# The shared expert spread over all sixteen loop bodies, and sums of result rows between its units at the end

**Profile.** How to read it: one execution, slowest core, us unless ns; L and a number is a source line. 1 busy time by engine, 2 the same in 40 slices (tenths; PEclk the granted TensorE clock), 3 DMA queues, 4 the chain that set the end, 5 groups by cost and what they waited for, 6 DMA issues and landing times.

```text
span 1145.5 us, 26191 instructions
## 1 busy us (share of the span) xinstructions
PE 975.9 (85%) x6592; PEld 741.5 (65%) x6593; DVE 740.7 (65%) x2510; ACT 688.6 (60%) x2341; POOL 681.1 (59%) x947
## 2 busy tenths in 40 slices
PE   4888888888888888888868999999999998998860
PEld 2776777677777777776645777777777665664540
DVE  4687888888788888877753444444444444442577
ACT  3777788888788888877622444444454655562110
POOL 1266677676677776766563665656666777776000
PEclk9998999999999999989868999999999999999895
DMA  6410011110110111103013232333323333331659
GB/s 165 168 35 31 31 36 36 34 39 31 33 39 31 39 33 33 39 31 132 30 59 96 77 83 79 81 79 80 80 79 79 97 98 100 100 100 36 213 177 317
DMA packets 90275, 90.37 MB, mean 79 GB/s; under 512 B 21277, under 2 KB 71562, under 8 KB 89860
## 3 DMA queue, kind: packets, MB, share of 16 engines
q1 hardware_dynamic: 72452, 55.34, 17.4%
q0 software_dynamic: 17792, 34.67, 9.3%
HBM read 49.72 MB, written 42.31 MB: 80 GB/s over the span
## 4 chain that ended last, share of the span: by engine, by line
PE 75%; DVE 8%; issue 6%; DMA 5%; POOL 3%; ACT 1%; SPq 0%; POOLq 0%; DVEq 0%; ACTq 0%
PE ps L1078 11%; PE ps L949 10%; PE ps L1089 9%; PE ps L926 6%; DVE kvbd L690 4%; PE ps L974 4%; PE ps L1115 3%; PE ps L964 3%; PE ps L1099 3%; PE ps L1105 3%; PE ps L1073 3%; PE ps L1083 3%; PE ps L1042 2%; DMA w_gu<-y_rows 2%; PE ps L954 2%
## 5 line engine op out<-in xcount | busy, mean ns | idle before, releaser
L449 POOL DMA_INDIRECT y_rows<-y_sb,xin x288 | 283.0, 983 | 157.1 <-DVE y_sb L853 82.9
L431 POOL DMA_INDIRECT x_rows<-payload,slot x256 | 251.4, 982 | 147.8 <-DVE slot L772 85.5
L847 DVE TENSOR_TENSOR h<-sg,ps 128x128 f32<-128x128 f32 x288 | 82.7, 287 | 196.5 <-ACT sg L585 196.5
L1078 PE MATMUL ps<-w_gu,xT 128*128 x576 | 176.0, 388 | 18.3 <-issue 18.3
L1089 PEld LDWEIGHTS ps<-w_dn,hT 128*128 128x128 f32 x576 | 94.1, 188 | 103.8 <-ACT hT L590 68.2
L949 PE MATMUL ps<-vt,pT 128*128 128x108 f32 x1024 | 149.7, 293 | 0.0
L590 ACT COPY hT<-ps 128x128 f32<-128x128 f32 x288 | 76.7, 266 | 110.7 <-PE ps L1083 109.1
L949 PEld LDWEIGHTS ps<-vt,pT 128*128 128x128 f32 x1024 | 134.8, 205 | 11.4 <-issue 11.1
L585 ACT ACTIVATE sg<-ps 128x128 f32<-128x128 f32 x288 | 80.6, 280 | 88.2 <-PE ps L1078 66.3
L1089 PE MATMUL ps<-w_dn,hT 128*128 x576 | 129.1, 306 | 5.0 <-DVE y_sb L853 2.1
L475 ACT ACTIVATE prob<-prob 128x616 f32<-128x616 f32 x128 | 91.6, 717 | 53.4 <-DVE prob L721 53.1
(11 more groups left out here) (137 smaller groups left out, 2048.3 us busy)
## 6 DMA issues: line engine op xcount, KB each, us to landing
xin<-x_rows SPq DMA_DIRECT2D x288, 65.0 KB, 1.8
w_gu<-y_rows SPq DMA_DIRECT2D x16, 1024.0 KB, 8.2
y_rows<-y_sb,xin POOLq DMA_INDIRECT x288, 2.3
w_gu<-in_gu SPq DMA_DIRECT2D x2, 2048.0 KB, 9.9
x_rows<-payload,slot POOLq DMA_INDIRECT x256, 2.5
out<-x_all SPq DMA_DIRECT2D x16, 256.0 KB, 5.5
w_dn<-in_dn SPq DMA_DIRECT2D x1, 2048.0 KB, 9.0
ctx_sb<-in_ctxT SPq DMA_DIRECT2D x64, 29.2 KB
```

Source lines behind the costliest of these rows:

```text
L431: nc.gpsimd.indirect_dma_start(x_rows, bass.IndirectOffsetOnAxis(ap=slot[:, v, k:k + 1], axis=0), payload[:, v, k, :], None).then_inc(sent ...
L449: nc.gpsimd.indirect_dma_start(y_rows, bass.IndirectOffsetOnAxis(ap=xin[:, u, D:D + 1].bitcast(U32), axis=0), y_sb[:, u, :], None, bounds_ ...
L1078: after(nc.tensor.matmul(ps_gu[u % 2][:, 0:2 * H], xT[:, u % 2, :], w_gu[:, bass.ds(e * (2 * H), 2 * H)], start=True, stop=True), xT_d, n, ...
```

**Starting point.**

| what | before |
|---|---|
| PE, PEld, DVE, ACT, POOL busy | 85%, 65%, 65%, 60%, 59% of the span |
| PE, stretch 760 to 790 us (units in the body) | 29.10 us busy of 30 |
| PE, stretch 980 to 1000 us (no units) | 17.80 us busy of 20 |
| POOL, the same two stretches | 18.29 us of 30, 15.43 us of 20 |
| a scatter on POOL (L449) | 0.98 us, and 0.30 us to the next |
| the last scatter begins; the first loads of y_rows are issued | 1053.22; 1055.43 us |
| a unit on VectorE (L781) | 0.69 us |
| memory traffic in the last two fortieths of the span | 177 and 317 GB/s |

**Computes.**

```python
def ffn(x, ...):                       # x: [64, 128, 128], flat: [8192, 128]
    scores = softmax(flat @ router_w.T + router_bias)
    topk_scores, topk_idx = top_k(scores, 4)
    topk_scores = topk_scores / clip(topk_scores.sum(-1), 1e-12)
    h = silu(einsum('nd,ehd->neh', flat, gate_w)) * einsum('nd,ehd->neh', flat, up_w)
    expert_out = einsum('neh,edh->ned', h, down_w)
    sel = take_along_axis(expert_out, topk_idx[:, :, None], axis=1)
    out = (sel * topk_scores[:, :, None]).sum(axis=1)
    # the shared expert, 512 wide
    out = out + silu(flat @ sgate_w.T) * (flat @ sup_w.T) @ sdown_w.T
    return out
x = x + tanh(g_xattn) * attention(layernorm(x), ctx)
x = x + tanh(g_ffn) * ffn(layernorm(x), ...)
```

**Modification.** MID falls from 9 to 8, and each of the 16 bodies does two units of the shared expert, behind tiles 6 and 14: an even body the first half of chunk c, an odd one the second half. The Fori loop now holds two bodies. Behind the loop are six chunks instead of five; from their fifth unit on, VectorE does one combine after a unit, as long as the chunk to be summed lies ahead of the current one, and the rest at the end. The 64 units, 288 tiles and 16 combines stay. (TensorE's own code for the units behind the loop is unchanged but for its count.)

```diff
--- before.py
+++ after.py
@@ -34,7 +34,7 @@
 TOKENS = B * T
 CHUNKS = B // 4
 EARLY = 2
-MID = 9
+MID = 8
 ROW = D + 2
 STRIDE = TOKENS + 128
 DUMMY = E * STRIDE
@@ -47,7 +47,7 @@
 TW = EAT + U3 + 2
 EHALF = 12
 PER = 2
-UNIT_AT = (1, 6, 10, 14)
+UNIT_AT = (6, 14)
 PADS_SP = 20
 NOWHERE = 1 << 20
 
@@ -258,14 +258,15 @@
             count = n[u // len(places) + 2]
             return ins._wait_ge(places[u % len(places)], count)
 
-        def bodies(eng, body):
-
-            body(0, shared=True, first=True)
-            with eng.Fori(1, MID) as j:
-                body(j, shared=True)
-            with eng.Fori(MID, TG - 1) as j:
-                body(j, shared=False)
-            body(TG - 1, shared=False, last=True)
+        def bodies(body, fori):
+
+            body(0, 0, 0, first=True)
+            body(1, 0, 1)
+            with fori(1, MID - 1) as c:
+                body(2 * c, c, 0)
+                body(2 * c + 1, c, 1)
+            body(TG - 2, MID - 1, 0)
+            body(TG - 1, MID - 1, 1, last=True)
 
         def numbers(eng, numbers_sb, at, n, top):
 
@@ -595,7 +596,7 @@
                 need(act, hs_d, unit - 1)
                 nc.scalar.activation(ssg[:, k % 2, :], ps_g[:, :], ACT.Silu).then_inc(ssg_d, 1)
 
-            def body(j, shared, first=False, last=False):
+            def body(j, c, half, first=False, last=False):
                 n = counts(act, j, U3 // PER + 1)
                 for u in range(U3):
                     silu(n, u)
@@ -603,12 +604,12 @@
                         h_turned(n, u - 1)
                     if not (last and u >= U3 - 2):
                         evac(n, u + 2)
-                    if shared and u in UNIT_AT:
-                        mixed_silu(j, UNIT_AT.index(u))
+                    if u in UNIT_AT:
+                        mixed_silu(c, 2 * half + UNIT_AT.index(u))
 
             for u in range(2):
                 evac(counts(act, 0, 1), u)
-            bodies(act, body)
+            bodies(body, act.Fori)
             h_turned(counts(act, TG - 1, U3 // PER), U3 - 1)
 
 
@@ -867,18 +868,18 @@
                 nc.vector.scalar_tensor_tensor(out=xs, in0=ps_y[:, :], scalar=tg[:, 1:2], in1=xs,
                                                op0=ALU.mult, op1=ALU.add).then_inc(take_d, 4)
 
-            def body(j, shared, first=False, last=False):
+            def body(j, c, half, first=False, last=False):
                 n = counts(dve, j, U3 // PER)
                 for u in range(U3):
                     hidden(n, u)
                     if not (first and u < 2):
                         result(n, u - 2)
-                    if shared and u - 2 in UNIT_AT:
-                        mixed_hidden(j, UNIT_AT.index(u - 2))
-                if shared:
-                    mixed_take(j)
-
-            bodies(dve, body)
+                    if u - 2 in UNIT_AT:
+                        mixed_hidden(c, 2 * half + UNIT_AT.index(u - 2))
+                if half:
+                    mixed_take(c)
+
+            bodies(body, dve.Fori)
             for u in range(2):
                 result(counts(dve, TG), u - 2)
 
@@ -894,14 +895,16 @@
                     nc.vector.tensor_tensor(xs, xs, yld[:, c % 4, :, k, :], ALU.add).then_inc(acc_d, 1)
 
             late = EARLY + MID
-            for c in range(late, CHUNKS):
-                for u in range(4):
-                    shared_hidden(4 * c + u, u)
-                    if u == 0 and c > late:
-                        take(c - 1)
-                combine(c - late)
+            ready = 0
+            for n in range(4 * late, B):
+                shared_hidden(n, n % 4)
+                if n % 4 == 0 and n > 4 * late:
+                    take(n // 4 - 1)
+                if n >= 4 * late + 4 and ready < n // 4:
+                    combine(ready)
+                    ready += 1
             take(CHUNKS - 1)
-            for c in range(CHUNKS - late, CHUNKS):
+            for c in range(ready, CHUNKS):
                 combine(c)
 
         @block.tensor
@@ -1116,24 +1119,24 @@
                                      w[:, W_SD + 128 * k:W_SD + 128 * (k + 1)], start=k == 0 and q == 0,
                                      stop=k == NS - 1 and q == 3).then_inc(sy_p, 1)
 
-            def body(j, shared, first=False, last=False):
+            def body(j, c, half, first=False, last=False):
 
                 es = numbers(pe, tab_sb, j * TW + EAT, EHALF, E - 1)
                 n, n16 = counts(pe, j, U3 // PER + 1), counts(pe, j, 2, dma=True)
                 for u in range(U3):
                     gate_up(n, u, es[u + 2])
-                    if shared and u in UNIT_AT:
-                        mixed_gate(j, UNIT_AT.index(u))
-                    if shared and u - 1 in UNIT_AT:
-                        mixed_up(j, UNIT_AT.index(u - 1))
+                    if u in UNIT_AT:
+                        mixed_gate(c, 2 * half + UNIT_AT.index(u))
+                    if u - 1 in UNIT_AT:
+                        mixed_up(c, 2 * half + UNIT_AT.index(u - 1))
                     if not (first and u < 2):
                         down(n, u - 2, es[u])
                     if not (first and u == 0):
                         turn_h(n, u - 1)
                     if not (last and u >= U3 - 2):
                         turn_x(n16, n, u + 2)
-                    if shared and u - 3 in UNIT_AT:
-                        mixed_down(j, UNIT_AT.index(u - 3))
+                    if u - 3 in UNIT_AT:
+                        mixed_down(c, 2 * half + UNIT_AT.index(u - 3))
                     if u == EHALF - 3:
                         es = es + numbers(pe, tab_sb, j * TW + EAT + EHALF, U3 + 2 - EHALF, E - 1)
                 if last:
@@ -1144,7 +1147,7 @@
 
             for u in range(2):
                 turn_x(counts(pe, 0, 1, dma=True), counts(pe, 0, 1), u)
-            bodies(pe, body)
+            bodies(body, pe.Fori)
 
 
             for u in range(PER):
```

**Predicted.** TensorE was taken to bound the loop bodies and transfers the paired steps behind the loop. 1144 us less 14 in the loop and 10 in the last stage made 1120 us, 8 in 10 within 1106 to 1133.

**Effect.** Faster: a run takes 3.7% less time than it did.

The changed kernel takes 1101.56 us, the median of four runs (1098.08 to 1104.70), against 1143.66 us for the kernel before in four runs: a ratio of 0.9633, with a 95% interval of 0.9595 to 0.9671.

The account below looks back on a forecast made before the run.

Parts of the forecast that it names:

- transfers pace a unit with its sum at 4.1 us: Behind the loop: with stores, transfers at 317 GB/s allow about 4.1 us per chunk, above VectorE's 2.87 plus 0.69 us.
- TensorE limits a body with two units, at 24.7 us: In the loop: two units in every body take 24.7 us each on TensorE, still above GpSimd's 23.1 us.
- the loop ends 14 us earlier: First scatter to last result row: sixteen bodies take 395 us instead of 409, carrying 32 units instead of 36.
- loads of result rows start 5 us after the loop and not 16: At the loop's end: loads start some 5 us after TensorE's last tile instead of 16 us.
- the last stage takes 96 us instead of 106: From TensorE's end of the loop to the kernel's end: 96 us, 10 us less than before.
- 13 us of first units: Start of the last stage: units before the first paired step take thirteen us.
- fifteen steps of a unit and a sum at 4.1 us: Middle of the last stage: fifteen paired steps, a sum following a unit on VectorE, about 4.1 us each.
- five units alone in 13 us: In the last stage: five units that stand alone, without a paired sum, at 2.6 us each.
- 9 us of last sum and store: End of the last stage: the last sum and its store take 9 us.
- all eleven sums behind the last unit down to transfers: Last stage before the change: transfers set the pace of eleven sums after the last unit, 285 GB/s, TensorE idle.
- TensorE might fall to the low clock there: Last stage: TensorE, pausing between units, gets the low clock; 24 units at 5.2 us make about 1158 us; slower 0.03.

**Why the direction was right and the size wrong.**

The forecast was 24 us faster, 1120 us; measured were 42.1 us, 1101.6 us against 1143.7 us. The time fell by two causes of like size. Behind the loop, VectorE's sums and the loads that feed them now run while TensorE still has units to do, where most sums used to wait until TensorE was done: with the new order there alone the kernel took 1120.1 us against 1142.3 us, 22.2 us less. In the loop, the shared expert's units are spread over all sixteen bodies: with that alone it took 1117.8 us, 24.5 us less. In the trace of the whole change 18.5 us are saved up to the loop's end and 22.6 us behind it. The size was wrong mainly behind the loop: the forecast let transfers pace a unit with its sum at 4.1 us, but VectorE paced them, at 3.56 us.

- **That TensorE limits a body with two units, at 24.7 us: right.** Bodies took 25.0 us in the mean, with TensorE busy 47.85 of 50 us. Before, nine bodies with four units took 29.2 us and seven without units 21.9 us (the forecast had 20.9); four units thus cost 7.4 us, 1.85 us each. Nine and seven such bodies make 416 us, sixteen of 25.0 us make 400. Of these 16 us, 7.4 are four units fewer in the loop, and the other 9 are that two units cost 3.1 us and not 3.7. TensorE was busy 20.83 of 23.2 us in a stretch without units. Its weight loads for the down projection waited 6.0 us a body there for ScalarE's copy, 4.6 to 5.0 us in a body with two units and 2.8 us in one with four, and its pauses that the profile gives to no engine were 1.8, some 0.6 and 0.8 us: units fill waits. How much of the 9 us comes from which of them, or from the new places of the units, is not shown.
- **That the loop ends 14 us earlier: a little low, and near by some luck.** From the first result row to the last it was 15.7 us, and 18.5 us when counted from the first unit of the shared expert. The forecast took 395 from 409 us, and both were low (400 and 416 by the bodies above), so that the errors nearly cancelled. The rest lies at the loop's start, which the sum left out: the first result row came 34.1 us after the first unit of the shared expert and not 37.0. Before, a unit stood behind tile 1, where TensorE had just idled and its matmuls took twice as long (a pair of 1.92 us there, 1.02 us later; the granted clock of those 10 us was 0.67). That this unit is the reason was not tested by itself; with the loop alone changed it was 34.3 us, with the order alone 36.1.
- **That loads of result rows start 5 us after the loop and not 16: right**, 4.4 us after the end of the last result row. GpSimd's scatters need 1.285 us a tile, 23.1 us a body; bodies of 21.9 us left it behind, bodies of 25.0 us do not. This is not the cause by itself: with the loop changed and the old order kept, the loads started as early, and the last stage became 6.7 us shorter and not 22.6.
- **That the last stage takes 96 us instead of 106: the step that failed. It took 83.3 us.** Its terms were 13 us of first units (measured 13.3), fifteen steps of a unit and a sum at 4.1 us (61.5; measured fourteen in 49.9 us, 3.56 us each), five units alone in 13 us (14.4 us, with the fifteenth sum among them), and 9 us of last sum and store (5.6 us). Of the 13 us that these terms have too much, 7.5 are the pace of a unit with a sum, the largest part; 4.1 are the fifteenth step, which fell among the lone units and cost 1.4 us there; and 3.4 are the end.
- **Why that pace was wrong.** The forecast let transfers set it and took their rate, 317 GB/s, from the last fortieth of the span before, an average that includes the end, in which little is moved (117 GB/s from 1139 us on). It also put all eleven sums behind the last unit down to transfers; five of them ran back to back, and only six waited for a load. (Between the units before stood five sums, not four.) The rate was to be had from the same trace where VectorE waits for loads. The timeline of the kernel before, near its end, all engines:

```profile
1108.88 13.98 DVE L894 TENSOR_TENSOR x_all<-x_all,w_gu 128x512 f32<-128x512 f32 x20
...
1114.97 0.51 SPq L365 DMA_DIRECT2D w_gu<-y_rows  x1
...
1117.75 0.51 SPq L365 DMA_DIRECT2D w_gu<-y_rows  x1
...
1120.53 0.54 SPq L365 DMA_DIRECT2D w_gu<-y_rows  x1
...
1123.24 2.87 DVE L894 TENSOR_TENSOR x_all<-x_all,w_gu 128x512 f32<-128x512 f32 x4 [0.39 <-DMA w_gu<-y_rows]
...
1126.59 2.87 DVE L894 TENSOR_TENSOR x_all<-x_all,w_gu 128x512 f32<-128x512 f32 x4 [0.47 <-DMA w_gu<-y_rows]
...
1129.97 2.87 DVE L894 TENSOR_TENSOR x_all<-x_all,w_gu 128x512 f32<-128x512 f32 x4 [0.51 <-DMA w_gu<-y_rows]
```

The loads for the last three sums were issued 2.78 us apart and waited for 3.35 and 3.38 us apart, so here the transfers set the pace and not the return of buffers. A chunk (1 MB in, 256 KB out) every 3.35 us is 391 GB/s. At that rate transfers are no slower than VectorE: its product of a unit (0.68 us) and its sum (2.87 us) overlap a little and make 3.38 us, every fourth time 1.0 us more for the shared expert's result. With half of each load left out the kernel took 1102.8 us, no less than the change itself; with one of the four adds left out the step fell to 2.72 us, until VectorE waited for loads at 3.34 us. So VectorE sets the pace, and transfers come next.

- **That TensorE might fall to the low clock there: it did not.** In the paired steps it was busy 40.78 of 49.9 us with a granted clock of 1.00. The low one of the two levels (0.50 from 1123 to 1136 us, 1.2 GHz) came before the change, in the sums behind the last unit, where TensorE did nothing.
- **Four units that cost nothing more.** The changed kernel has 24 units behind its loop, the old loop with the new order 20, and their last stages take 83.3 and 82.6 us. Nearly half of the loop's 16 us is work moved there: the earlier loads make up for it, since the first sum comes 13.3 us after the loop and not 21.2. So behind the loop the savings of the two parts, 6.7 us by the loop alone and 23.3 us by the order alone, make 22.6 us together and not 30.

The Trainium skill, in "DMA: Bandwidth & Descriptors", section "Where 436 GB/s comes from", holds that for transfers between HBM and SBUF the HBM side binds at about 358 GB/s, which it works out as one core's half of a stack's 716 GB/s. By that, an estimate from the page, a chunk of 1.31 MB would need 3.66 us. The traces here, of one core, lie above it: 391 GB/s by the rows above, with loads and stores together, so the measurement decides. The same page's ceiling for the fabric, 435 GB/s, is not contradicted by any run here.

**What to carry to other kernels.**

Before a serial rest of sums is called bound by anything, its pace is best read at the place where the engine shows a wait for the transfer, start to start, and not from the traffic of a slice that includes the end. Where one engine does a stage's matmuls and another its sums, put one sum after each unit as long as both have work: the order alone was worth 22 us here. Side work that fills waits in a loop was cheaper spread thin: two units in each of sixteen bodies cost 3.1 us a body, four in nine 7.4 us. Their places changed too (behind tiles 6 and 14, no longer 1 and 10), and no run separates that from their number.

**What the hardware showed that was not expected.**

- Loads and stores of 1 MB and 256 KB ran together at 391 GB/s (3.35 us a chunk) while VectorE's adds over the same buffers kept their 0.70 us; traffic cut from 351 to 217 GB/s left a sum at 2.87 us. No run here shows contention between them.
- Profiled runs of kernels with the same first stage started the first unit of the shared expert at 583.1 to 590.6 us. A difference of spans between two traces has to be counted from where the change begins: 4.5 us of the 45.7 us here lie ahead of the first changed line of work.
